# Causal mask by a positional select on GpSimd, head orders by row group, and another order at the end, in a fused attention and expert layer

**Trace summary.** How to read it: one execution, slowest core, us unless ns; L and a number is a source line. 1 busy time by engine, 2 the same in 40 slices (tenths; PEclk the granted TensorE clock), 3 DMA queues, 4 the chain that set the end, 5 groups by cost and what they waited for, 6 DMA issues and landing times.

```text
span 818.6 us, 17806 instructions
## 1 busy us (share of the span) xinstructions
PE 739.3 (90%) x5839; PEld 338.1 (41%) x5839; DVE 673.0 (82%) x1866; ACT 676.1 (83%) x1527; POOL 594.5 (73%) x537
## 2 busy tenths in 40 slices
PE   7978888879989999999999999999999989999886
PEld 6622222214444445444445445444544445442224
DVE  7679989898878887887888879788877988887883
ACT  4778979698888897988889887888988888898880
POOL 4017677847978878696877879686877968779890
PEclk9997989899999999999999999999999999999888
DMA  8965121264514432351334334133432632330395
GB/s 241 292 214 202 37 78 51 66 190 119 119 42 139 135 111 56 102 131 60 93 106 131 121 82 132 71 75 105 133 105 53 152 101 69 99 62 20 77 135 131
DMA packets 58349, 90.85 MB, mean 111 GB/s; under 512 B 8960, under 2 KB 41344, under 8 KB 58256
## 3 DMA queue, kind: packets, MB, share of 16 engines
q1 hardware_dynamic: 43200, 75.21, 33.1%
q0 software_dynamic: 10784, 12.53, 6.9%
q10 hardware_dynamic: 4272, 1.98, 0.8%
HBM read 61.29 MB, written 28.06 MB: 109 GB/s over the span
## 4 chain that ended last, share of the span: by engine, by line
PE 43%; DVE 20%; ACT 14%; POOL 12%; issue 10%; DMA 1%; DVEq 0%; POOLq 0%; ACTq 0%; SPq 0%
PE bank L980 17%; DVE W L1304 10%; PE bank L1015 6%; PE bank L995 6%; ACT U L834 5%; DVE junk_V L1296 5%; POOL W L680 4%; PE bank L1036 4%; ACT junk_A L826 3%; POOL W L669 3%; PE bank L1020 3%; ACT W L855 2%; PE bank L1044 2%; POOL weighted_y L644 2%; DVE W L1308 2%
## 5 line engine op out<-in xcount | busy, mean ns | idle before, releaser
L1304 DVE SCALAR_TENSOR_TENSOR W<-bank,U 128x512 f32<-128x512 f32 (+1 forms) x512 | 300.6, 650 | 24.2 <-ACT U L834 22.5
L980 PE MATMUL bank<-W,VS 128*10 128x512 f32 (+3 forms) x1536 | 298.9, 510 | 23.1 <-ACT W L855 12.4
L980 PE MATMUL bank<-U,usel 128*10 128x512 f32 (+3 forms) x1536 | 295.4, 508 | 0.0
L1296 DVE TENSOR_SCALAR_CACHE_REDUCE junk_V<-bank 128x512 bf16<-128x512 f32 (+3 forms) x445 | 218.3, 533 | 62.6 <-PE bank L1036 61.8
L834 ACT ACTIVATE U<-bank 128x512 f32<-128x512 f32 (+1 forms) x512 | 252.4, 598 | 18.0 <-PE bank L1044 17.4
L669 POOL TENSOR_TENSOR W<-W,causal 128x512 f32<-128x512 f32 x127 | 165.5, 1304 | 111.7 <-DVE W L1304 59.6
L680 POOL TENSOR_TENSOR W<-W 128x1024 f32<-128x1024 f32 (+2 forms) x159 | 233.9, 1482 | 11.1 <-DVE W L1304 2.0
L855 ACT ACTIVATE W<-W 128x256 f32<-128x256 f32 (+2 forms) x225 | 191.5, 876 | 16.9 <-POOL W L669 15.6
L1044 PE MATMUL bank<-QS,KS 48*128 48x512 bf16 (+3 forms) x768 | 149.2, 331 | 19.1 <-DVE W L1304 12.3
L826 ACT ACTIVATE junk_A<-bank 128x512 bf16<-128x512 f32 (+3 forms) x195 | 87.6, 458 | 49.1 <-PE bank L1036 48.5
L1036 PE MATMUL bank<-KS,QS 48*128 48x512 bf16 (+3 forms) x640 | 101.0, 325 | 2.3 <-DVE parts L1240 1.6
(11 more groups left out here) (166 smaller groups left out, 672.9 us busy)
## 6 DMA issues: line engine op xcount, KB each, us to landing
wb<-in_experts SPq DMA_DIRECT2D x39, 707.0 KB, 5.5
qk_parts<-parts SPq DMA_DIRECT2D x8, 768.0 KB, 6.5
KS<-qk_parts SPq DMA_DIRECT2D x192, 32.0 KB
QS<-qk_parts SPq DMA_DIRECT2D x192, 32.0 KB
xt_all<-sorted_x SPq DMA_DIRECT2D x39, 130.0 KB, 5.6
sorted_x<-xt_all SPq DMA_DIRECT2D x3, 1300.0 KB, 13.2
xn_row<-weighted_y POOLq DMA_DIRECT2D x6, 512.0 KB, 7.3
v_stationary<-vb SPq DMA_DIRECT2D x4, 640.0 KB, 5.5
```

What stands on the lines that cost most here:

```text
L980: last = pe.matmul(acc[32 * g:32 * g + VW, lo:HALF], usel[:, :] if of_u else VS[q % 2][:, j, :, g], (U if of_u else W)[n % NU][:, g, 0:HAL ...
L1296: last = vec.tensor_scalar(junk["V"][k_th % 2][:, at:at + w], piece(m)[:, at:at + w], 0.0, None, ALU.max, ALU.add, accum_out=msum[:, m // ...
L1304: vec.scalar_tensor_tensor(W[n % NU][:, g, 0:w], score(n, g), 0.0, U[n % NU][:, g, 0:w], ALU.max, ALU.mult).then_inc(w_done, 1)
```

**Starting point.**

| what | value |
|---|---|
| median of 3 runs | 822.8 us (821.18 to 823.24) |
| profiled execution | 820.33 us, span 818.6 us |
| granted PE clock, mean | 0.964 |
| PE busy | 739.3 us (90%) |
| ACT busy | 676.1 us (83%) |
| DVE busy | 673.0 us (82%) |
| POOL busy | 594.5 us (73%) |
| the chain that ended last | PE 43%, DVE 20%, ACT 14%, POOL 12%, issue 10%, DMA 1% |

**Computes.**

```python
xn = layernorm(x)
# attention, per batch and head
q, k, v = split(xn @ W_attn + b_attn)
s = q @ k.T
s = s - s.mean(-1)
s = s / (abs(s).mean(-1) + 1e-6) * score_gain
s = where(causal, s, -1000)
r = maximum(s, 0) ** 4
att = r / (r.sum(-1) + 1e-6)
y = (att @ v) @ W_proj + b_proj
# experts, weighted by the softmax of the top two gate logits
h = (xn @ w1[e] + b1[e]) * (xn @ w2[e] + b2[e])
o = silu(h @ wg[e] + bg[e]) @ w3[e] + b3[e]
out = x + y + sum_of_top2(prob * o)
```

**Patch.**

- The mask of W on POOL is a select by position (affine_select) in place of a product with the tile causal. The mask of the last step stays a product on DVE.
- Scores of a step begin with the odd head of each pair where the last piece before them was of an even head (HEADS). Pieces with two parts are issued two at a time, part by part in turn. ACT and DVE follow the order of the scores.
- The expert matmuls of the last batch (experts_of_last) stand before the last average and no longer behind it.
- ACT issues the stores of the first three batches only after the sums and the y of the last batch have landed. Before, it issued them as soon as the expert rows were added.
- Behind the eight dummy matmuls at the end, PE does two more once the sums are in, and one more behind each of five scale steps.

```diff
--- before.py
+++ after.py
@@ -93,6 +93,7 @@
             PIECE_COUNT.append({k: v + (k == e) for k, v in PIECE_COUNT[-1].items()})
     assert len(PIECE_COUNT) - 1 == NP * NQ
     PIECE_ENGINE = [e for of_n in PIECE_AT for _, e in of_n]
+    HEADS = [(1, 0, 3, 2) if (PIECE_AT[n][-1][0] % 2 == 0) else (0, 1, 2, 3) for n in range(ALL)]
     SCATTERS = TOPK * NT
     PER_STEP = 2
     POOL_SQUARES = [(1,), (1,), (1,), (1,), (0,), (0,), (0,), (0, 1), (), (1,), (1,), (1,)]
@@ -356,12 +357,12 @@
             return ap.to_broadcast([P, n])
 
         bank_of = lambda *who: bank[PLACE[who] % NBANK // 2][:, PLACE[who] % NBANK % 2, :]
-        def score(n, g):
+        def score(n, k):
 
             w = HALF - LOW[n % NS]
             if not NARROW[n % NS]:
-                return bank_of("score", 4 * n + g)[:, 0:w]
-            return bank_of("score", 4 * n + g % 2)[:, g // 2 * (HALF // 2):g // 2 * (HALF // 2) + w]
+                return bank_of("score", 4 * n + k)[:, 0:w]
+            return bank_of("score", 4 * n + k % 2)[:, k // 2 * (HALF // 2):k // 2 * (HALF // 2) + w]
 
         def score_pair(n, r):
 
@@ -666,8 +667,8 @@
                 slot, w = W[n % NU], HALF - LOW[n % NS]
                 if DIAG[n % NS] and n < ALL - 1:
                     pool.wait_ge(w_done, 4 * (n + 1))
-                    pool.tensor_tensor(slot[:, :, 0:P], slot[:, :, 0:P],
-                                       causal[:, :].unsqueeze(1).to_broadcast([P, 4, P]), ALU.mult).then_inc(w_mask, 1)
+                    pool.affine_select(out=slot[:, :, 0:P], in_=slot[:, :, 0:P], compare_op=ALU.is_ge, fill=0.0, base=0,
+                                       pattern=[[0, 4], [1, P]], channel_multiplier=-1).then_inc(w_mask, 1)
                 for p in range(2):
                     if by_pool(n, p):
                         if n == ALL - 1:
@@ -829,12 +830,12 @@
                             last.then_inc(p_used["A"], 1)
                     w = HALF - LOW[n % NS]
                     wait(act, used, n - NU + 1)
-                    for g in range(4) if not NARROW[n % NS] else ():
-                        act.wait_ge(s_ready, 4 * n + g + 1)
-                        act.activation(U[n % NU][:, g, 0:w], score(n, g), ACT.Relu).then_inc(u_ready, 1)
-                    for r in range(2) if NARROW[n % NS] else ():
-                        act.wait_ge(s_ready, 4 * n + r + 3)
-                        act.activation(U[n % NU][:, r::2, 0:w], score_pair(n, r), ACT.Relu).then_inc(u_ready, 2)
+                    for k, g in enumerate(HEADS[n]) if not NARROW[n % NS] else ():
+                        act.wait_ge(s_ready, 4 * n + k + 1)
+                        act.activation(U[n % NU][:, g, 0:w], score(n, k), ACT.Relu).then_inc(u_ready, 1)
+                    for k, g in enumerate(HEADS[n][0:2]) if NARROW[n % NS] else ():
+                        act.wait_ge(s_ready, 4 * n + k + 3)
+                        act.activation(U[n % NU][:, g::2, 0:w], score_pair(n, k), ACT.Relu).then_inc(u_ready, 2)
                     for kind, i in FFN_AT[n]:
                         evacuate(kind, i)
                     for b in side(n, S_SQUARE):
@@ -854,6 +855,8 @@
                         some = W[y % NU][:, 2 * p:2 * p + 2, 0:HALF - LOW[y % NS]]
                         act.activation(some, some, ACT.Square).then_inc(r_ready[y % NU], 1)
 
+            act.wait_ge(sums_in, 16 * (2 * NE + 2 + 4))
+            act.wait_ge(y_in[NE], 16 * 9)
             for b in range(NE):
                 act.wait_ge(res_e[b], 16 * TOPK)
                 act.dma_start(out_v[:, b * TB:(b + 1) * TB, :], xr[:, b * TB:(b + 1) * TB, :]).then_inc(res_out, 16)
@@ -1021,6 +1024,20 @@
                                                  w[:, IN_W3 + h * C:IN_W3 + (h + 1) * C], start=(h == 0), stop=(h == 1))
                 last.then_inc(mm[kind], 1)
 
+            def experts_of_last():
+
+                for e in "VA":
+                    wait(pe, p_used[e], PIECE_COUNT[-1][e])
+                pe.wait_ge(w_done, 4 * ALL)
+                pe.wait_ge(res_y, CH * NE)
+                pe.wait_ge(ev["my"], NPAIR)
+                pe.wait_ge(gathered, 16 * TOPK)
+                for c in range(CH):
+                    tiles = slice(c * TB // CH, (c + 1) * TB // CH)
+                    for k in range(TOPK):
+                        pe.matmul(bank[2][:, c, :], ident[:, :], gat[:, k, tiles, :].rearrange("p t c -> p (t c)"),
+                                  start=(k == 0), stop=False, skip_group_check=True)
+
             pe.wait_ge(route, ROUTE_PLACES)
             pe.wait_ge(part_cast, len(CASTS))
             pe.wait_ge(part_vec, len(BY_VEC))
@@ -1029,19 +1046,26 @@
                 if n < ALL:
                     if n % NS == 0:
                         pe.wait_ge(qk_in[par], (q // 2 + 1) * 16 * QUAD_LOADS)
-                    for m, _ in PIECE_AT[n]:
-                        wait_bank(pe, "piece", m)
-                        at = 0
-                        for g, t, k, w, _ in PIECES[m % NP]:
-                            last = pe.matmul(piece(m)[:, at:at + w], QS[par][in_rows[g % 2], g // 2, P * t:P * (t + 1)],
-                                             KS[par][in_rows[g % 2], g // 2, k:k + w], start=True, stop=True)
-                            at += w
-                        last.then_inc(p_ready, 1)
+                    some = [m for m, _ in PIECE_AT[n]]
+                    while some:
+                        of_two = some[:2] if len({len(PIECES[m % NP]) for m in some[:2]}) == 1 else some[:1]
+                        del some[:len(of_two)]
+                        for m in of_two:
+                            wait_bank(pe, "piece", m)
+                        at = [0] * len(of_two)
+                        for i in range(len(PIECES[of_two[0] % NP])):
+                            for j, m in enumerate(of_two):
+                                g, t, k, w, _ = PIECES[m % NP][i]
+                                last = pe.matmul(piece(m)[:, at[j]:at[j] + w], QS[par][in_rows[g % 2], g // 2, P * t:P * (t + 1)],
+                                                 KS[par][in_rows[g % 2], g // 2, k:k + w], start=True, stop=True)
+                                at[j] += w
+                                if i == len(PIECES[m % NP]) - 1:
+                                    last.then_inc(p_ready, 1)
                     (c, j), lo = STEPS[n % NS], LOW[n % NS]
-                    for g in range(4):
-                        if g < 2 or not NARROW[n % NS]:
-                            wait_bank(pe, "score", 4 * n + g)
-                        pe.matmul(score(n, g), KS[par][in_rows[g % 2], g // 2, P * j:P * (j + 1)],
+                    for k, g in enumerate(HEADS[n]):
+                        if k < 2 or not NARROW[n % NS]:
+                            wait_bank(pe, "score", 4 * n + k)
+                        pe.matmul(score(n, k), KS[par][in_rows[g % 2], g // 2, P * j:P * (j + 1)],
                                   QS[par][in_rows[g % 2], g // 2, HALF * c + lo:HALF * (c + 1)], start=True, stop=True).then_inc(s_ready, 1)
                 if n < ALL:
                     for kind, i in FFN_AT[n]:
@@ -1068,22 +1092,23 @@
                     average(y, 1, True)
                     average(y, 0, True)
                     average(y, 1, False).then_inc(used, 1)
-
-            for e in "VA":
-                wait(pe, p_used[e], PIECE_COUNT[-1][e])
-            pe.wait_ge(w_done, 4 * ALL)
-            pe.wait_ge(res_y, CH * NE)
-            pe.wait_ge(ev["my"], NPAIR)
+                if n == ALL:
+                    experts_of_last()
+
             pe.wait_ge(m_row, B * TB)
             pe.transpose(bank[0][:, 0, 0:P], mrow[:, 0, :, :].rearrange("p h n -> p (h n)"), ident[:, :]).then_inc(ms_t, 1)
-            pe.wait_ge(gathered, 16 * TOPK)
-            for c in range(CH):
-                tiles = slice(c * TB // CH, (c + 1) * TB // CH)
-                for k in range(TOPK):
-                    pe.matmul(bank[2][:, c, :], ident[:, :], gat[:, k, tiles, :].rearrange("p t c -> p (t c)"),
-                              start=(k == 0), stop=False, skip_group_check=True)
-            for _ in range(8):
-                pe.matmul(bank[0][:, 1, 0:P], ones[:, :], ones[:, :], start=True, stop=True)
+
+            def keep_busy(n):
+
+                for _ in range(n):
+                    pe.matmul(bank[0][:, 1, 0:P], ones[:, :], ones[:, :], start=True, stop=True)
+
+            keep_busy(8)
+            pe.wait_ge(sums_in, 16 * (2 * NE + 2 + 4))
+            keep_busy(2)
+            for k in range(1, NSC):
+                pe.wait_ge(fin_v, NSC * NE + k)
+                keep_busy(1)
             pe.wait_ge(fin_v, NSC * B)
             for c in range(CH):
                 for n in range(c * TB // CH, (c + 1) * TB // CH):
@@ -1299,14 +1324,14 @@
                         last.then_inc(p_used["V"], 1)
                 w = HALF - LOW[n % NS]
                 wait(vec, used, n - NU + 1)
```

(14 more changed lines are left out.)

**Outcome.** New time over old: 0.9815, so faster.

The changed kernel takes 806.3 us (median of 8 runs, 805.8 to 808.4) beside 821.4 us before in the same comparison: the ratio is 0.9815, with a 95% interval of 0.9803 to 0.9828, or 15.1 us less.

The account below looks back on a forecast made before the run. It took TensorE as busiest where the change acts (95.2 of 100 us) and POOL as full before the final chain (19.1 of 20). Terms -1.5 -3 +3 -2.5 -1 +0.7 = -4.3 us gave 818.5 us, range 811 to 824.

Parts of the forecast that it names:

- The step that failed: Masks on POOL: 0.28 us saved on each of 127, nearly all inside POOL's idle time; counted 1 us early, 0.5 us at the end.
- A second part of the same step: Masks before the final chain, 780 to 800 us, where POOL is busy 19.1 of 20 us: 0.5 us counted.
- The estimate of 1,020 ns for 512 columns: Mask select on POOL, by a line through 283 ns at 128x128 and 2,002 ns at 128x1024, against the product's 1,304 ns.
- 36 us: POOL time saved over 127 masks at 0.28 us each, nearly all inside its idle time.
- The orders: Alternating paired pieces of two parts in two of twelve steps: -3 us counted; starting scores at the other head only evens odd counts.
- bound of 8.5 us: Most that alternating pieces could save: an estimated 0.27 us in each of 32 steps, at one cycle of 2.4 GHz per column.
- the risk that the same banks are awaited: Slower case: alternation gives nothing, moved expert matmuls and deferred stores cost their full 3 and 3 us: about 826 us.
- The end: Behind the last masks: expert matmuls +3, sums' transfer without stores -2.5, clock by dummy matmuls -1, deferred stores +0.7 us.
- Expert matmuls ahead of the last average: PE's 3.6 us of expert matmuls, before off the path: +3 us, part fitting into PE's wait for the last squares.
- The transfer of the sums without the stores beside it: Stores no longer share the 4.93 us transfer of the sums, beside 2.4 us issue-to-landing for the last stores: -2.5 us.
- The clock at the end: Dummy matmuls should lift the clock, 0.63 while PE was busy 3.39 us from 809.6 us on: -1 us.
- The held stores: The deferred 1.5 MB, three stores of a batch, meets the last stores: +0.7 us.

**Why the prediction was wrong.**

The prediction was 818.5 us, in a range of 811 to 824 us. It had the direction right and the size wrong: the kernel went from 821.4 to 806.3 us.

**The main cause is the select on GpSimd.** The kernel before with the select in place of the product, and nothing else, took 807.7 us beside 821.9 us (ratio 0.983, 0.9808 to 0.9852). The whole change with the product put back took 822.3 us (ratio 1.0006, 0.9992 to 1.0019). So all of the gain hangs on the select.

**The step that failed: the time saved on the masks lies "nearly all inside" POOL's idle time and is worth 1.5 us.** It was worth 14.2 us. The prediction read the 111.7 us that POOL waited before its masks as slack, but this idle time is the wait for DVE's W. When that wait ends, ACT's square and PE's average wait for the mask itself. How long an engine idles before an operation tells nothing of how soon others need its result. The row that tells it stood on the page before:

```profile
L855 ACT ACTIVATE W<-W 128x256 f32<-128x256 f32 (+2 forms) x225 | 191.5, 876 | 16.9 <-POOL W L669 15.6
```

ACT was idle for 15.6 us until masks. In the changed kernel ACT's idle time there is 2.6 us in all, and with the select alone 1.3 us. The prediction cited only the wait ahead of POOL and not the one behind it. The trace of before says the same of step 3 in the first quads: it lasted 5.28 us in the mean, and 4.12 us with the select alone. The next lines are of the kernel before: first PE in such a step in the chain of waits, at a granted clock of 0.50 (start us, us, what), then the list of waits from 60 to 180 us (waiter <- releaser: us in total, times, longest us):

```profile
110.36 3.60 PE bank L980 x16
113.97 0.49 PE bank L1036 x4
...
PEld bank L980 <- ACT W L855: 18.4, 19, 2.1
...
ACT W L855 <- POOL W L669: 10.4, 14, 1.5
```

The averages of an earlier step stand ahead of the next pieces in PE's order, and their weight loads waited 18.4 us for ACT's squares, which had waited 10.4 us for the masks. In the changed kernel the first of these waits is 11.6 us in the same window (13.8 us with the select alone), and the second is no longer among the listed ones. PE's wait for ACT's copies of the averages, 7.1 us there before, fell to 1.5 us as well.

**A second part of the same step: the end.** From 780 to 800 us POOL was busy 19.1 of 20 us before, and the prediction counted 0.5 us for the masks there. In the last two quads, together some 85 us long, the select alone gained 4.7 us. POOL's chain at their end, before:

```profile
787.49 2.84 POOL W L669
790.33 1.52 POOL xn_row L654
791.85 1.32 POOL W L669
...
796.24 1.32 POOL W L669
```

Where an engine is the chain, every mask counts whole. One masked block in this list spans 2.84 us, so more than the pure length of a mask was in the chain. After, POOL is still the chain for the last 20 us before the last average, with 2.32, 0.66 and 0.67 us for its masks: 1.8 us less for the three.

**The size of the select.** The estimate of 1,020 ns for 512 columns was made by a line through selects of 128 columns (283 ns) and 1,024 columns (2,002 ns). It took 644 ns with the select alone and 658 ns in the changed kernel. The longer one runs over an inner dimension of 8 columns, the mask and the short one over one of 128. A third select in the trace of before also has an inner dimension of 8, and it too is slow per column, though in bf16 (640 ns for 264 columns):

```profile
L606 POOL TENSOR_SCALAR_AFFINE_SELECT same_expert_earlier_tile<-same_expert_earlier_tile 128x264 bf16<-128x264 bf16 x2 | 1.2, 640 | 0.0
```

So the line was drawn through two different patterns. That the short inner dimension is the reason fits all four selects, but no run changed it alone. The Trainium skill, in "GPSIMD Engine Reference", section "Engine selection", calls two-input elementwise work on GpSimd about 2 times slower than on VectorE and one-input work roughly at line rate. For two inputs the trace agrees: the same product took 1,304 ns on GpSimd and 740 ns on VectorE, where the mask of the last step is made. No run has the select on VectorE; on GpSimd it took about half of the product, 644 ns. This error and the first one multiply: POOL was freed of 82 us, not 36 us, and 17% of it (14.2 of 82) reached the end, not 4% (1.5 of 36).

**Early or free?** With two memsets behind each select, which hold POOL nearly as long as the product did, the kernel took 812.6 us; with the same memsets ahead of the select, so that the mask comes late too, 818.7 us; the kernel before took 822.5 us beside both. So of 14.2 us about 4.3 us came from POOL being free earlier, 6.1 us from the mask being ready earlier, and 3.8 us were not restored; each of the three is uncertain by about 2 us. With the memsets ahead, a mask ended 1.17 us behind its release, where the product took 1.27 to 1.30 us, and POOL was busy 580.9 us, where it was 594.5 us with the product. This may explain a part of the 3.8 us. Whether the second tile that the product reads costs others anything is open for the rest.

**The orders (pieces issued in turn, scores beginning with the other head): predicted -3 us, measured nothing.** With the orders alone the kernel took 822.2 us beside 821.9 us (ratio 1.0002, 0.9991 to 1.0013). The prediction's bound of 8.5 us was a bound on PE's own work, of which it counted 3 us. The piece matmuls lost 2.9 us of busy time (101.0 to 98.1 us). In the quads in the middle steps 4 and 11 became 0.13 and 0.07 us shorter, and step 10 became 0.09 us longer. In the one trace the loop is 2.3 us shorter in all, but the start is 1.9 us and the end 2.2 us longer; 1.1 us of the latter is in the matmuls of scales and projection (6.54 us beside 5.48 us, at a granted clock of 0.50 in the first 3.8 us). These matmuls took 6.30 us with the select alone too, where no order was changed, so at least this part need not come from the orders. That nothing is gained is shown by the times; what took back the 2.3 us is open. The prediction had named the risk that the same banks are awaited, but paid the orders all the same.

**The end (expert matmuls earlier, stores later, more dummy matmuls): predicted +0.2 us, measured +1.1 us alone.** The four terms were right in sign, and three of them nearly in size. Expert matmuls ahead of the last average: predicted +3, measured +3.1 us. The transfer of the sums without the stores beside it: -2.5 predicted, 4.93 to 1.88 us measured, -3.05 us. The clock at the end: -1 predicted, -1.4 us measured (5.48 to 4.07 us for the two groups of matmuls). The held stores: +0.7 predicted, +2.0 us measured. Their sum in the two traces is +0.6 us, and with the end changed alone the kernel was slower by a ratio of 1.0013 (1.0002 to 1.0025). The change to the end buys nothing on the kernel before; it trades four terms of 1 to 3 us against each other. The agreement of the clock term owes something to luck: with the old end the two groups of matmuls took 5.48 us in the trace of before, but 6.30 us with the select alone and 6.54 us with the orders alone, and with the new end 4.07 us in all three traces. Behind the last W the whole change took 20.8 us, and the select alone, with the old end, 21.2 us.

**The clock does not explain the gain.** The kernel's first three and last two quads have stretches at 1.2 GHz in every trace, while the middle runs at 2.4 GHz. By the clock records of the traces, from 74 us to the last W they sum to 41 us before, 34 us with the select alone and 24 us after. But with the memsets ahead of the select they sum to 51 us, ten more than before, and that kernel was 3.8 us faster. In the middle, at 2.4 GHz throughout, the select alone gained 3.3 us. A part of the gain at the two sides may still run through the clock; the runs do not separate it.

What stays open: the three parts alone sum to -1.55% (-1.70, +0.02, +0.13) and the whole to -1.85%. The intervals of the two overlap, so an interplay of the parts of some 0.3% is neither shown nor excluded.

**What to carry to other kernels.**

An engine's idle time ahead of an operation is no slack of that operation: look at who is released by it, and at how often the releaser's row stands behind idle time of the others. In a chain that hops over four engines within a step, a shorter operation on the least busy of the four (POOL at 73%) was worth more than work taken off the busiest (PE at 90%). The Trainium skill, in "Perfetto Trace Analysis", section "Identifying the Most-Contended Engine", says to optimize the most contended engine first, the one of the highest occupancy, but not to judge TensorE by the share of its matmuls. Of the other three ACT has the highest here (83%), and no run took work off it. What the runs do show is that 2.9 us taken off PE's pieces gave nothing, while 82 us taken off POOL gave 14.2 us, because ACT and PE waited for it. And a predicate by position costs about half of a product with a mask tile on GpSimd, 644 ns against 1,304 ns for 128x512 in f32.

**What the runs showed of the hardware.**

- On GpSimd a select over an inner pattern of 128 columns took 644 ns for 512 columns, while one over an inner dimension of 8 columns took 2,002 ns for 1,024 in f32 (1.26 and 1.96 ns for each column) and another one 640 ns for 264 in bf16 (2.42 ns).
- The same product of 128x512 with a mask tile in f32 took 1,304 ns on GpSimd and 740 ns on VectorE.
- The transfer of the sums took 4.90 to 5.09 us in the five traces with 1.5 MB of stores issued within 1.3 us of it, and 1.88 us in the three without them. In those three the expert matmuls stood ahead of it as well, so it also began about 3 us later behind the last W.
- The 16 matmul records of the scales took 3.02 us at the end of the kernel before, where the granted clock was 0.63, and 2.05 us at a granted clock of 1.00 behind dummy matmuls that kept PE busy.
